# Staggering the two input quantisations of the last feed-forward part, and unread products ahead of a row turn

## The diff under test

Sixteen unread products are put on TensorE after the output projection, ahead of its wait for the normalised rows. In the feed-forward, GpSimd smooths the whole row for up. VectorE smooths the gate's row, takes its peak and quantises it; it then takes up's peak, clips the turned gate values, quantises up, scales the gate's product and clips the turned up values. ScalarE's subtraction is gone. TensorE turns one quantised row, multiplies it, and then turns the other; its wait for the weights stands ahead of both.

```diff
@@ -1245,7 +1245,7 @@
         inv = (sb("inv_gate", [P, C], F32), sb("inv_up", [P, C], F32))
         s_w = (sb("s_wgate", [P, I], F32), sb("s_wup", [P, I], F32))
         inv_i, s_wd = sb("inv_inter", [P, I], F32), sb("s_wdown", [P, C], F32)
-        ident_b, nmagic = sb("ident_b", [P, P], BF16), sb("nmagic", [P, 1], F32)
+        ident_b = sb("ident_b", [P, P], BF16)
         xb = sb("xb", [P, C], BF16)
         shift = sb("shift", [P, 1], F32)
         am, sc, rsc = sb("am", [P, 2], F32), sb("sc", [P, 2], F32), sb("rsc", [P, 2], F32)
@@ -1447,6 +1447,9 @@
 
 
                 for h in range(2):
+                    if h == 0:
+                        pe.wait_ge(ident_done, 1)
+                        idle(m.ps[6], 16)
                     pe.wait_ge(ln.normed, h + 1)
                     for k in range(4):
                         c = (4 * h + k) * P
@@ -1500,13 +1503,12 @@
 
                 pe.wait_ge(ident_done, 1)
                 idle(TR[0], 36)
+                pe.wait_ge(w_in["ffn"], 16 * 2)
                 for z in range(2):
                     pe.wait_ge(q_done[z], 1)
                     for k in range(KT):
                         mm = pe.transpose(TR[z][:, :].bitcast(BF16)[:, k * P:(k + 1) * P], q[:, z, k * P:(k + 1) * P], ident_b[:, :])
                     mm.then_inc(q_turned, 1)
-                pe.wait_ge(w_in["ffn"], 16 * 2)
-                for z in range(2):
                     pe.wait_ge(qT_done, z + 1)
                     product(GU[z][:, :], lambda k: qT[:, z, k * P:(k + 1) * P], lambda k: w_io[:, k, z * I:(z + 1) * I])\
                         .then_inc(gu_ready, 1)
@@ -1600,8 +1602,6 @@
 
                 act.wait_ge(shifted, 1)
                 act.activation(m.xo[:, :], ln.sums[:, 0, :], ACT.Identity, bias=shift[:, 0:1], scale=ln.rstd[:, 0:1]).then_inc(saved, 1)
-                act.wait_ge(q_round, 2)
-                act.activation(q[:, 1, :], xs[:, 1, :], ACT.Identity, bias=nmagic[:, 0:1]).then_inc(q_done[1], 1)
                 act.wait_ge(gu_done, 1)
                 act.activation(sig, gu[:, 0, :], ACT.Sigmoid).then_inc(sig_done, 1)
 
@@ -1621,7 +1621,6 @@
                         dve.wait_ge(row_hi, n + 1)
                         split_lo(dve, part(n, 1), f32_row(n), WS if n < W_ROWS else 1.0, part(n, 0)).then_inc(row_lo, 1)
 
-                dve.memset(nmagic[:, :], -MAGIC)
                 dve.tensor_copy(ident_b[:, :], m.ident[:, :]).then_inc(ident_done, 1)
                 dve.wait_ge(kvq_hi, 1)
                 lo = slice(HD, 2 * HD)
@@ -1744,29 +1743,36 @@
 
                 dve.wait_ge(ln.normed, 3)
                 dve.wait_ge(c_in, 16 * 6)
-                dve.tensor_tensor(xs[:, 0, :], xb[:, :], inv[0][:, :], ALU.mult).then_inc(smoothed, 1)
-                dve.tensor_tensor(xs[:, 1, HALF:], xb[:, HALF:], inv[1][:, HALF:], ALU.mult).then_inc(smoothed, 1)
-                for z in range(2):
-                    dve.wait_ge(smoothed, z + 1)
-                    if z:
-                        dve.wait_ge(smoothed_pool, 1)
+
+                def peak_of(z):
                     dve.tensor_reduce(am[:, z:z + 1], xs[:, z, :], AX.X, ALU.max, apply_absolute_value=True).then_inc(am_done, 1)
-                dve.wait_ge(am_done, 2)
-                scale(sc[:, :], am[:, :], sc_done)
-                dve.wait_ge(sc_done, 1)
-                dve.reciprocal(rsc[:, :], sc[:, :]).then_inc(sc_done, 1)
-                dve.wait_ge(sc_done, 2)
-                dve.tensor_scalar(xs[:, 0, :], xs[:, 0, :], rsc[:, 0:1], MAGIC, ALU.mult, ALU.add).then_inc(q_round, 1)
-                dve.wait_ge(q_round, 1)
-                dve.tensor_scalar(q[:, 0, :], xs[:, 0, :], MAGIC, None, ALU.subtract).then_inc(q_done[0], 1)
-                dve.tensor_scalar(xs[:, 1, :], xs[:, 1, :], rsc[:, 1:2], MAGIC, ALU.mult, ALU.add).then_inc(q_round, 1)
-                for z in range(2):
+
+                def quantise(z):
+                    dve.wait_ge(am_done, z + 1)
+                    scale(sc[:, z:z + 1], am[:, z:z + 1], sc_done)
+                    dve.wait_ge(sc_done, 2 * z + 1)
+                    dve.reciprocal(rsc[:, z:z + 1], sc[:, z:z + 1]).then_inc(sc_done, 1)
+                    dve.wait_ge(sc_done, 2 * z + 2)
+                    dve.tensor_scalar(xs[:, z, :], xs[:, z, :], rsc[:, z:z + 1], MAGIC, ALU.mult, ALU.add).then_inc(q_round, 1)
+                    dve.wait_ge(q_round, z + 1)
+                    dve.tensor_scalar(q[:, z, :], xs[:, z, :], MAGIC, None, ALU.subtract).then_inc(q_done[z], 1)
+
+                def quantised_turned(z):
                     dve.wait_ge(q_turned, z + 1)
                     turned_clipped(qT[:, z, :], TR[z][:, :].bitcast(BF16), qT_done)
 
+                dve.tensor_tensor(xs[:, 0, :], xb[:, :], inv[0][:, :], ALU.mult).then_inc(smoothed, 1)
+                dve.wait_ge(smoothed, 1)
+                peak_of(0)
+                quantise(0)
+                dve.wait_ge(smoothed_pool, 1)
+                peak_of(1)
+                quantised_turned(0)
+                quantise(1)
                 dve.wait_ge(gu_ready, 1)
                 dve.scalar_tensor_tensor(out=gu[:, 0, :], in0=GU[0][:, :], scalar=sc[:, 0:1], in1=s_w[0][:, :],
                                          op0=ALU.mult, op1=ALU.mult).then_inc(gu_done, 1)
+                quantised_turned(1)
                 dve.wait_ge(gu_done, 1)
                 dve.tensor_tensor(gu[:, 1, :], gu[:, 0, :], s_w[1][:, :], ALU.mult).then_inc(gu_done, 1)
                 dve.wait_ge(gu_done, 2)
@@ -1845,7 +1851,7 @@
                 pool.tensor_scalar(shift[:, :], ln.mv[:, 0, 0:1], ln.rstd[:, 0:1], -1.0, ALU.mult, ALU.mult).then_inc(shifted, 1)
                 pool.wait_ge(ln.normed, 3)
                 pool.wait_ge(c_in, 16 * 6)
-                pool.tensor_tensor(xs[:, 1, 0:HALF], xb[:, 0:HALF], inv[1][:, 0:HALF], ALU.mult).then_inc(smoothed_pool, 1)
+                pool.tensor_tensor(xs[:, 1, :], xb[:, :], inv[1][:, :], ALU.mult).then_inc(smoothed_pool, 1)
                 ln.pool_root(pool, 2)
 
 
```

## The computation

```python
x = _layernorm(x + _L1_attn_ref(x, Wq, Wkv, Wo))
x = _layernorm(x + _L1_xattn_ref(x, ctx, Wq, bq, Wk, bk))      # Q = x Wq^T + bq
x = _layernorm(x + _L1_ffn_ref(x, ...))                        # H = 1024, I = 512

def _dynamic_quant(x, inv_smooth):
    xs = x.astype(float32) * inv_smooth
    scale = maximum(max(abs(xs), axis=-1, keepdims=True) / 127, 1e-08)
    return clip(round(xs / scale), -127, 127), scale

def _L1_ffn_ref(x, ...):
    x_flat = x.reshape(-1, H).astype(bfloat16)
    qg, sg = _dynamic_quant(x_flat, inv_gate)
    qu, su = _dynamic_quant(x_flat, inv_up)
    gate_out = (qg @ w_gate.T) * sg * s_wgate
    up_out = (qu @ w_up.T) * su * s_wup
    inter = clip(silu(gate_out) * up_out, -10, 10).astype(bfloat16)
    qi, si = _dynamic_quant(inter, inv_inter)
    return (qi @ w_down.T) * si * s_wdown
```

## The kernel as it stood

| What | Value |
|---|---|
| time, median of 3 runs | 590.94 us |
| profiled execution, its time | 590.59 us |
| span of its slowest core (core 6) | 588.7 us (the cores: 573.4 to 588.7) |
| PE, DVE, ACT, POOL busy | 87%, 72%, 56%, 43% of the span |
| core 6: last product of the output projection ends | 497.0 us |
| core 6: split of the turned rows ends, queries start | about 503.3 us |
| core 6: 36 unread products (L54) | 553.67 us, 7.93 us |
| core 6: `xb` ready | 557.34 us |
| GpSimd, half a row smoothed (L1848, 512 elements) | 557.43 us, 2.20 us |
| GpSimd, a product of 1,024 elements elsewhere (L1815) | 2.13 us |
| VectorE, gate smoothed (L1747, 1,024 elements) | 557.38 us, 1.23 us |
| VectorE, both peaks (L1753) | 560.10 us, 2.33 us |
| VectorE, scales; reciprocals | 0.17 us; 0.17 us |
| VectorE, rounding of 1,024; its subtraction; a clip | 0.75; 0.69; 0.69 us |
| ScalarE, subtraction for up (L1604) | 565.04 us, 1.15 us |

### Profiler output for the unedited kernel

The page is one execution under the profiler, slowest core; times in us unless marked ns, Lnnn a source line. Parts: engine busy times, 40 slices in busy tenths (PEclk is TensorE's granted clock), DMA queues, the critical chain, the costliest instruction groups (busy, mean ns, idle before and its releaser), DMA issues. The chain is left out here.

```text
span 588.7 us, 12931 instructions; the slowest of 8 cores (573.4 to 588.7 us)
## 1 busy us (share of the span) xinstructions
PE 510.0 (87%) x4926; PEld 316.9 (54%) x4926; DVE 423.0 (72%) x832; ACT 327.4 (56%) x686; POOL 252.0 (43%) x326
## 2 busy tenths in 40 slices
PE   4679689999999999997889899999888897898972
PEld 2345445656565656563445355555785674894430
DVE  3668648887887878767747887788578896385675
ACT  4558548687877776666623323322358894476120
POOL 2476556869686966330000012033356582405200
PEclk9998879999999999997999999999998999799988
DMA  8765976989797967995944073030039911559400
GB/s 237 225 183 98 178 144 141 187 162 209 136 186 167 186 141 115 204 189 126 174 96 169 0 270 160 1 142 1 1 97 323 320 50 37 252 215 191 96 0 36
DMA packets 101406, 86.08 MB, mean 146 GB/s; under 512 B 90208, under 2 KB 91744, under 8 KB 100064
## 3 DMA queue, kind: packets, MB, share of 16 engines
q1 hardware_dynamic: 98688, 72.28, 51.2%
q0 software_dynamic: 2464, 12.85, 9.0%
q10 hardware_dynamic: 192, 0.13, 0.1%
HBM read 66.10 MB, written 0.52 MB: 113 GB/s over the span
## 5 line engine op out<-in xcount | busy, mean ns | idle before, releaser
L325 PE MATMUL bank<-wb_h,xT 128*128 128x384 f16 x512 | 149.3, 337 | 15.0 <-DVE wb_l L76 8.2
L546 ACT ACTIVATE a_probs<-bank,a_nmax 128x128 f16<-128x128 f32 (+3 forms) x128 | 68.3, 533 | 43.4 <-DVE a_nmax L588 28.8
L325 PE MATMUL bank<-wb_l,xT 128*128 128x384 f16 x256 | 86.4, 337 | 0.0
L588 DVE TENSOR_REDUCE a_nmax<-bank 128x2 f32<-128x256 f32 (+3 forms) x64 | 52.5, 820 | 43.0 <-PE bank L374 42.8
L325 PEld LDWEIGHTS bank<-wb_h,xT 128*128 128x128 f16 x512 | 51.0, 100 | 45.4 <-DVE wb_l L76 9.0
L547 ACT ACTIVATE bank<-bank,a_nmax 128x128 f32<-128x128 f32 (+3 forms) x128 | 65.0, 508 | 0.0
L754 POOL TENSOR_TENSOR a_t<-a_qk,a_cos 128x256 f32<-128x256 f32 x32 | 25.6, 800 | 67.0 <-ACT a_qk L501 51.8
L76 DVE SCALAR_TENSOR_TENSOR a_probs<-bank,a_probs 128x256 f16<-128x256 f32 (+3 forms) x64 | 52.1, 814 | 1.8 <-ACT bank L547 1.8
L300 PE MATMUL bank<-a_v_h,a_probsT 128*128 128x33 f16 x320 | 38.0, 180 | 10.4 <-DMA a_probsT<-a_probs 7.7
L843 POOL TENSOR_TENSOR de_rstd<-de_ve,de_half 128x1 f32<-128x1 f32 x12 | 6.6, 550 | 84.7 <-DVE de_ve L824 84.7
L736 POOL TENSOR_TENSOR wb_l<-x,wb_h 128x768 f16<-128x768 f32 x24 | 39.6, 1652 | 2.0
(11 more groups left out here) (322 smaller groups left out, 1451.2 us busy)
## 6 DMA issues: line engine op xcount, KB each, us to landing
x<-in_w_attn POOLq DMA_DIRECT2D x24, 384.0 KB, 5.1
s<-in_w_q SPq DMA_DIRECT2D x1, 4096.0 KB, 15.4
s<-in_w_xq SPq DMA_DIRECT2D x2, 2048.0 KB, 13.6
l_s<-in_w_o SPq DMA_DIRECT2D x1, 4096.0 KB, 17.9
s<-in_w_xk SPq DMA_DIRECT2D x1, 4096.0 KB, 20.4
l_s<-in_ctxT SPq DMA_DIRECT2D x1, 4096.0 KB, 14.6
x<-in_w_attn SPq DMA_DIRECT2D x8, 384.0 KB, 8.6
s<-in_ctx_rows SPq DMA_DIRECT2D x1, 3072.0 KB, 11.1
```

The lines of the kernel that those rows point to most:

```text
L325: mm = pe.matmul(LIN[i % 2][:, 0:QKV], m.xT[:, i, k, int(p == 2), :], (w_l if p == 1 else w_h)[:, lg % 2, k, :], start=(n == 0), stop=(n = ...
L546: act.activation(probs[:, u % RING, 0:n], SC[u % 4][:, 0:n], ACT.Exp, bias=shift).then_inc(exp_hi, 1)
L588: dve.tensor_reduce(nmax[:, u % RING:u % RING + 2], pair(u)[:, :, 0:key_len(u)], AX.X, ALU.max, negate=True).then_inc(peaked, 1)
```

## On the chip

Faster: a run takes 1.2% less time than it did.

| | before | after |
|---|---|---|
| time, median of 4 runs | 590.88 us | 581.73 us (581.22 to 584.56) |
| ratio, 95% interval | | 0.9882 (0.9842 to 0.9921) |
| span of the slowest core in the profile | 588.7 us (core 6) | 579.3 us (core 4) |
| first row turn to the end of the score products, that core | 40.2 us | 37.6 us |
| bfloat16 rows ready to the read of the up product, that core | 15.2 us | 11.6 us |

A forecast was written before the change was run, and what follows sets the result against it. TensorE with its clock was taken to bound the row-turn stretch, VectorE's chain of dependent steps the quantisations. Gains of 2.3 + 3.1 = 5.4 us off 590.9 gave 585.5 us, range 582 to 589.5.

The forecast's parts named there:

- both mechanisms: TensorE with its clock bounds the row-turn stretch; VectorE's chain of dependent steps bounds the quantisation stretch.
- both terms: The two summed gains: 2.3 us at the row turns and 3.1 us at the quantisations.
- Row turns: Last layer's first normalised rows: unread products fill TensorE's idle 3.62 us, clock stays up, query products save 2.3 us.
- Quantisations: Feed-forward: earlier rounding and full-clock gate product bring the up product's reader from 572.50 to 569.4 us, 3.1 us less.
- the first rounding: Gate's row on VectorE: 1.65 and 1.17 us skipped ahead, GpSimd delays a little; values 2.1 us sooner, at 562.2.
- The gate product at full clock: TensorE's gate product, before at half clock for most of its length and read at 570.19 us, ends at 565.9.
- The strongest way to the other side: Clock falls in both places, unread products delay turns, GpSimd and VectorE block each other, second quantisation ends later: 592 us.

The follow-up runs named there:

- The repeated run: The whole change, unaltered, measured again on one chip beside the variant with 16-column unread products, against the kernel before: ratio 0.9856 (0.9812 to 0.99) from four executions.

## Afterwards

### Why the prediction was right in its mechanism and short in its sum

The forecast was 585.5 us (582 to 589.5), 5.4 us less than before and within 2%. The kernel took 581.73 us, a ratio of 0.9882 (0.9842 to 0.9921): faster by 7.0 us, within 2%. The direction and both mechanisms held, and both terms came out larger than forecast. The median lies 0.3 us below the range's low end; 590.88 us times the ratio is 583.9, inside it. That 583.9 is 1.6 us below the forecast, of which the two stretches explain 0.7.

The main cause is the shorter way from the bfloat16 rows to the read of the up product, 15.4 us before and 11.6 after in the mean of the eight cores, 3.8 us. With the quantisations changed alone it is 11.6 us in every core, and the kernel had a ratio of 0.9919 (0.9871 to 0.9967). The second cause is the clock of the first query products, 2.3 us in the mean: from the first row turn to the end of the score products 40.1 us before and 37.8 after. Counted by what acts, TensorE's clock is the larger part: these 2.3 us and 1.8 of the 3.8.

- **Row turns, forecast 2.3 us.** The forecast took 3.62 us of idle TensorE to be filled by about 3.5 us of unread products, the clock to stay up, and 5.1 us of products to become 2.8. The rates that it named, 12 and 20 products per microsecond, would make them 3.1; the 2.8 fits the row of 506 to 508 us, which has 22 products in 2 us. Measured in the slowest cores: 3.62 us of products, clock 1.00 throughout, 40.2 us to 37.6, so 2.6 us. The term was sized on one core whose clock fell only after the turns; in others it fell before, and the turns themselves took 1.97 us instead of 1.11. In one core of eight the clock fell behind the turns all the same, to 0.50 for 2 us, and the stretch was 39.3. With the unread products cut to 16 columns the stretch was 39.6 to 41.0 us in all eight, so it is TensorE's work that holds the clock. The Trainium skill, "TensorE: Matmul & The Clock Gate", section "Part 1: The HAM clock gate", says that the throttled state is the default and that activity releases it; the trace agrees, with 0.50 behind 3.24 us of idle time and 1.00 behind the filled gap in seven of eight cores.
- **That this gain reaches the end** is shown less firmly. With the unread products alone the ratio was 1.0003 (0.9946 to 1.006), where the slowest core of the profile had lost more to a later low clock (42.5 us for the stretch, and 2.3 more in the one behind it). On top of the quantisations, wide products gave 0.9856 and narrow ones 0.9895, 2.3 us apart.
- **Quantisations, forecast 3.1 us.** Measured 3.6 in the slowest cores, 3.8 in the mean. The term was under-sized at the first rounding: the forecast let GpSimd's whole row hold it up and put the values 4.9 us behind the bfloat16 rows (562.2 against 557.34); they came after 4.5. Of the 2.8 us of steps that the change takes out ahead of it, 2.5 came through. The rounding took 0.87 us instead of 0.75, the peak began 0.12 us later behind the smoothing, and the half row and the peak that went had taken 0.13 us less of VectorE's time than their durations say. From there the steps came within 0.3 us of the forecast, and the up product was read after 11.6 us where 12.1 was forecast.
- **The gate product at full clock** was a right step. With 48 for 36 unread products ahead of the turn of the quantised rows and nothing else, the kernel of before kept its clock at 1.00 and the stretch fell from 15.4 us to 13.6: 1.8 of the 3.8 us are the clock. The remaining 2.0 are the shorter way to the first rounding and the new order behind it: with GpSimd smoothing only half of up's row the stretch was 12.9 us in six cores, so the whole row on GpSimd is 1.3 of them and the order of the steps about 0.7, counted in this sequence. That kernel's time did not show its part: the stretches would give a ratio of about 0.993, and it was 0.9971 (0.9922 to 1.0021).
- **The strongest way to the other side**, the clock falling all the same and the two engines holding each other up, did not come: the way from the rows to the up product's read was 11.6 us in all eight cores, and the row stretch 37.6 in seven.
- **What stays open.** The stretches give 2.3 + 3.8 = 6.1 us and the ratio 7.0 (4.7 to 9.3). The repeated run gave 0.9856 (0.9812 to 0.99). The difference lies within the intervals. The kernels with the quantisations alone and with the narrow products also measured lower than their stretches give, by 1.0 and 2.4 us, the one with half of up's row and the one with the unread products alone higher, by 2.7 and 1.5; no run here puts these differences anywhere, and in the profiles all other stretches behind the first row turn are the same before and after (16.5 and 16.2 us).

### What to carry to other kernels

A step behind a pause of TensorE may run at half clock; here unread products that ended as the data arrived cost no time and kept the clock up in seven of eight cores, and behind a filler that was too short, 36 products where 48 fit, the clock still fell. Two equal chains on one engine are better run one behind the other when what follows the first can overlap the second; move what the second needs to an idle engine even if that engine is slower. Here that was 1.3 us against sharing the row between both; no run left the whole row to VectorE. For a small gain in a program whose slowest core changes from run to run, measure the stretch in all cores: the one that ends in the up product's read was 11.6 us in all eight cores of each kernel with the whole new order, where the whole time's interval was near 1% wide.

### What was unexpected

- **VectorE and GpSimd take turns by whole instructions.** GpSimd took 3.17 us for 1,024 elements that started with VectorE's 1.22 us product, and 2.13 elsewhere: it waited for that product and then ran for 2.0 us, near its own pace. In the kernel before it was the other way round as well: VectorE's product of 512 elements took 1.65 us, and ended 0.5 us after GpSimd's. The peak beside it took 1.22 us, and 1.20 in the kernel with GpSimd's half row, where GpSimd had finished, so it lost nothing. The Trainium skill, "SBUF — State Buffer", section "SBUF: two separate sides", has an exclusive lock on the port pair that the two share: a VectorE instruction with two SBUF inputs, or a GpSimd one that reads SBUF, keeps it to its end if it started first, and the other is blocked. The trace agrees, with 3.17 us against 2.13. The whole row on GpSimd cost the critical chain only the 0.12 us by which the rounding beside it was longer (0.87 against 0.75 us where GpSimd had finished).
- **The granted clock has other values than 1.00 and 0.50.** With the unread products alone, core 1 showed 0.81 in every 4 us from 532 to 564 us and 0.67 to 0.83 in the 16 us ahead of that; core 0 showed 0.81 from 520 to 552, while cores 2 and 3 of the same die showed 1.00 from 516 to 540. It cost the slowest core of that profile 4.9 us (42.5 against 37.6), in a stretch where TensorE had no pause from 514 us on, and 2.3 us in the one behind it. Why those cores and that run was not found.
